# A graph layer and a routed FFN: inputs laid out ahead, a turned adjacency, sums in place, statistics by pairs

### What does this kernel compute?

```python
def gnn(A, X, W, b):                     # per node: max over its first 25 neighbours
    scores = where(A != 0, -arange(N), -inf)
    vals, idx = top_k(scores, 25)
    agg = where(valid, X[idx], -inf).max(axis=2)
    agg = where(degree <= 25, maximum(agg, 0), agg)
    return relu(concat([X, agg]) @ W + b)
def ffn(x, route_id, Wi, bi, Wr, br, Ws, bs, Wo, bo):   # 64 tiles of 128 tokens, one expert each
    h = relu(x @ Wi.T + bi)                             # 128 -> 256
    for l in range(2):
        h = relu(h @ Ws[l].T + bs[l] + h @ Wr[l, e].T + br[l, e] + h)   # 256 x 256, 16 experts
    return h @ Wo.T + bo
x = x + gnn(adj, layernorm(x), ...)
x = x + ffn(layernorm(x), ...)
```

### Which lines change?

x and the output are laid out as [partition, tile, feature]; the weights come turned and shared and routed ones in one array; Wi and Wo come turned; small vectors are gathered in two arrays. A second copy of the adjacency comes turned, without the rows of the hub tiles, so ScalarE makes the ranking's operand straight from the load, and all turning on the chip but that of the left-over rows goes. Each graph has 9 loads (8 turned tiles and the hub tile) in 4 buffers. Eighteen weights are loaded in the first stage, the others into a ring of 16 places as stores end. The shared weights are summed in place (no copies), the routed ones in their ring place. One statistics instruction takes two tiles, interleaved, so that what it gives for even and odd elements is each tile's own result.

```diff
+LOADS = 9
+BUFS = 4
+RING = 16
-    MASK_AT = [[0, 0, 0, 2, 3, 5, 10], [0, 0, 1, 2, 4, 6, 7]]
+MASK_AT = [[0, 1, 2, 3, 4, 5, 6, 7], [8, 9, 10, 18, 21, 23, 28, 31]]
-    RANK_PE = [[10, 14, 18, 22, 22, 23, 23, 24], [17, 20, 22, 24, 27, 30, 37, 38]]
+RANK_PE = [[1, 2, 3, 4, 5, 6, 7, 8], [17, 20, 22, 24, 27, 30, 37, 38]]
-    RANK_ACT = [[19, 19, 22, 27, 27, 27, 30, 32], [17, 21, 24, 26, 27, 30, 37, 39]]
+RANK_ACT = [[2, 3, 4, 5, 6, 7, 8, 9], [17, 21, 24, 26, 27, 30, 37, 39]]
-    TOP_AT = [[5, 7, 8, 14, 15, 21, 22, 24], [12, 12, 12, 15, 17, 18, 21, 26]]
+TOP_AT = [[1, 7, 8, 14, 15, 21, 22, 24], [12, 12, 12, 15, 17, 18, 21, 26]]
-    RANK_DVE = [6, 8, 14, 14, 15, 21, 22, 24]
+RANK_DVE = [2, 3, 4, 5, 6, 7, 8, 9]
+WLOAD_AT = [12] * 18
...
-                        if s > 0:
-                            sp.dma_start_transpose(adjT[:, :, (n % TT) * P:(n % TT + 1) * P], mask[:, n % MASKS, :]
-                                                   ).then_inc(s_turn[n % MASKS], 16)
-                        if i + 4 < IT:
-                            load_adj(s, i + 4)
+                    for jt in at(MASK_AT[s > 0], p - 1):
+                        n = load_number(s, jt) + BUFS
+                        sp.wait_ge(s_mask, s * IT + jt + 1)
+                        if n < B * LOADS:
+                            load_adj(n)
...
+                if s == 0:
+                    for m in at(WLOAD_AT, p):
+                        load_weight(m)
+                for m in range(NW):
+                    if STORES_AT[m] + 1 == s * NP + p and m >= L and m + RING < NW:
+                        load_weight(m + RING)
...
+                    if k == 0 and i == 0:
+                        wait_stores(act)
...
-                    act.activation(mask[:, n % MASKS, :], adj_sb[:, q % 4, :].bitcast(U32), ACT.Sign
+                    if i >= MASKS:
+                        act.wait_ge(s_rank, 2 * (i - MASKS + 1))
+                    act.activation(adjT[:, i % MASKS, :], adj_sb[:, n % BUFS, 0:COLS].bitcast(U32), ACT.Sign
                                    ).then_inc(s_mask, 1)
...
                         if jt == 0:
-                            for i, many in enumerate(turns((s + 1) * TT)):
-                                pe.wait_ge(s_turn[i], 16 * many)
                             if s > 0:
+                                pe.wait_ge(s_norm, s + 1)
+                                pe.wait_ge(s_noderow, s)
...
-                        for jt in range(NG):
-                            mm = pe.transpose(ffn_b[bank(("mask", i))][:, jt * P:(jt + 1) * P],
-                                              mask[:, i % MASKS, jt * P:(jt + 1) * P], identb[:, :])
...
-                            mm = pe.transpose(ffn_ps[bank(("weight", m))][:, (kc * HC + hc) * P:(kc * HC + hc + 1) * P],
-                                              w_in[m % NIN][:, hc, kc * P:(kc + 1) * P], ident[:, :])
...
+            def pair_stats(which, i, b):
+
+                dve.bn_stats(stats[:, which, i:i + 2, :].rearrange("p t s -> p (t s)"),
+                             xs[:, b % 4, i:i + 2, :].rearrange("p t c -> p c t"))
...
-                    dve.tensor_tensor(mv[:, which, :, :], halves[0], halves[1], ALU.add)
-                    step(dve.tensor_tensor(apart[:, which, :], halves[0][:, :, :, 0], halves[1][:, :, :, 0],
-                                           ALU.subtract))
-                    step(dve.scalar_tensor_tensor(out=apart[:, which, :], in0=apart[:, which, :], scalar=C / 4.0,
-                                                  in1=apart[:, which, :], op0=ALU.mult, op1=ALU.mult))
-                    step(dve.tensor_tensor(mv[:, which, :, 1], mv[:, which, :, 1], apart[:, which, :], ALU.add))
-                    dve.tensor_scalar(mv[:, which, :, 1], mv[:, which, :, 1], 1.0 / C, EPS, ALU.mult, ALU.add
+                    dve.tensor_scalar(var[:, which, :], stats[:, which, :, 2], 1.0 / C, EPS, ALU.mult, ALU.add
                                       ).then_inc(s_var, 1)
...
-                    step(dve.tensor_copy(wsI[:, m, :], ffn_ps[bank(("weight", m))][:, :]))
-                    dve.tensor_copy(o, wsI[:, m, :]).then_inc(s_wfold, 1)
...
-                    dve.tensor_tensor(o, ffn_ps[bank(("weight", m))][:, :], wsI[:, (m - L) // NE, :], ALU.add
+                    dve.wait_ge(s_wload[slot(m)], 16 * times(m))
+                    dve.tensor_tensor(ring[slot(m)], ring[slot(m)], wsI[:, (m - L) // NE, :], ALU.add
                                       ).then_inc(s_wfold, 1)
```

More of the change, by code:

```diff
@@ L3 @@
 import concourse.bass as bass
+import numpy as np
 from concourse import mybir
@@ L70, with gnn_ffn_program @@
 AWAYS = 1
-def gnn_ffn_program(nc, x, adj, gnn_W, gnn_b, route_id, Wi, bi, Wr, br, Ws, bs, Wo, bo, out):
-    B, N, C = x.shape
-    IT = N // P
+HUB_LOAD = 2
+MASK_AT = [[0, 1, 2, 3, 4, 5, 6, 7], [8, 9, 10, 18, 21, 23, 28, 31]]
+STATS_AT = [25, 29, 37, 40]
+NORM_AT = [2, 6]
+STD_AT = [2, 5]
+NEWTON_AT = [2, 6]
+XN_AT = [[3, 14, 15, 19], [7, 7, 11, 13]]
+HI_AT = [19, 19]
+RANK_PE = [[1, 2, 3, 4, 5, 6, 7, 8], [17, 20, 22, 24, 27, 30, 37, 38]]
+RANK_ACT = [[2, 3, 4, 5, 6, 7, 8, 9], [17, 21, 24, 26, 27, 30, 37, 39]]
+TOP_AT = [[1, 7, 8, 14, 15, 21, 22, 24], [12, 12, 12, 15, 17, 18, 21, 26]]
+ROWS_AT = [24, 30]
+REDUCE_AT = [[7, 10, 31, 35], [13, 28, 35, 35]]
+SUM_AT = [4, 6]
+SUM_STATS_AT = [5, 6]
+H0_AT = [7, 7]
+XT_PE = 0
+XT_ACT = 1
+HUBT_PE = 2
+HUBT_ACT = 1
+GNN_AT = [3, 4, 5, 5]
+TURN_PE = [13, 14]
+TURN_ACT = [8, 9]
+W_PE = [16, 16, 16, 16]
+W_ACT = [11, 11, 13, 13]
+LAYER_PE = [[17, 18, 19, 22, 22, 23, 27, 27], [27, 28, 29, 32, 32, 36, 37, 38]]
+LAYER_ACT = [[17, 17, 22, 22, 25, 25, 26, 27], [27, 29, 29, 32, 34, 35, 36, 39]]
+OUT_AT = [38, 39]
+Y_AT = [38, 40]
+VERDICT_AT = 37
+SPLIT_AT = 27
+GATHER_AT = [[12, 22, 25, 25, 28, 32, 32, 33, 34, 43, 44, 47, 47, 52, 54, 58, 59, 60, 60, 62, 62, 62, 62, 62,
+    65], [34, 34, 34, 38, 38, 38, 43, 45, 45, 48, 50, 52, 52, 54, 54, 54, 56, 61, 62, 66, 70, 70, 71, 71, 73]]
+FIRST_W_AT = 11
+TOTALS_AT = 37
+COUNT_AT = 43
+SUM_TOTALS_AT = 2
+FLAG_AT = 1
+NUMBER_AT = 3
+LIST_AT = 3
+FIND_AT = 8
+FOUND_AT = 8
+LEFT_ADJ_AT = 14
+LEFT_MASK_AT = 13
+LEFT_TURN_AT = 14
+LEFT_GATHER_AT = [30, 30, 30, 31, 32, 32, 34]
+LEFT_MAX_AT = 40
+LEFT_HI_AT = 41
+LEFT_LO_AT = 40
+ROUTE_AT = 25
+PICK_AT = 30
+ZERO_AT = 24
+SETUP_AT = 11
+FIRST_AT = 11
+RANK_DVE = [2, 3, 4, 5, 6, 7, 8, 9]
+VEC_AT = 24
+WEIGHTS_AT = [NP + p for p in (
+    0, 1, 2, 3, 4, 5, 6, 7, 9, 10, 11, 12, 14, 15, 16, 17, 19, 21, 22, 24, 25, 26, 27, 28, 29, 31, 32, 33,
+    34, 36, 37, 38, 39, 40)]
+STORES_AT = [at_ + 3 for at_ in WEIGHTS_AT]
+WLOAD_AT = [12] * 18
+def gnn_ffn_program(nc, x, adj, adj_turned, gnn_W, vecs, route_id, Wi, Wt, biases, Wo, out):
+    B, _, IT, C = x.shape
+    N = IT * P
     T = B * IT
@@ L79, in gnn_ffn_program @@
     CW = COLS // CHUNKS
-    HID = Wi.shape[0]
+    HID = Wi.shape[1]
     HC = HID // P
-    L, NE = Wr.shape[0], Wr.shape[1]
+    NB, L = biases.shape[0], 2
+    NE = Wt.shape[0] // L - 1
     E1 = NE + 1
-    NB = L * NE + L + 1
     NG = len(CAPS)
     BANK = 512
-    SMALL = 7 + 2 * SPLITS
+    SMALL = 6
     TABROW = N + P
@@ L130, in gnn_ffn_program @@
[L130 to L141, removed]
@@ L165, in gnn_ffn_program @@
-    STORES_AT = [at_ + 3 for at_ in WEIGHTS_AT]
-    x_t = x.rearrange("b (t p) c -> b p t c", p=P)
-    x_rows = x.rearrange("b (t p) c -> (b t) p c", p=P)
     adj_t = adj.rearrange("b (t p) n -> (b t) p n", p=P)
     adj_rows = adj.rearrange("b n m -> (b n) m")
-    out_t = out.rearrange("b (t p) c -> b p t c", p=P)
-    out_rows = out.rearrange("b (t p) c -> (b t) p c", p=P)
+    adj_cols = adj_turned.rearrange("b (t p) n -> (b t) p n", p=P)
     tables = [nc.dram_tensor(f"feature_table{b}", [TABROW, C], F32, kind="Internal").ap() for b in range(B)]
@@ L284, in gnn_ffn_program @@
         hT_flat = hT[:, :, :, :, :].rearrange("p a j t c -> p (a j t c)")
[L285 to L289, removed]
+        ring = [hT_flat[:, i * WROW:(i + 1) * WROW] for i in range(RING - IT)] + [wst[:, i, :] for i in range(IT)]
         bias_in = xnT[0:NB, 2 * HC:3 * HC, :].rearrange("p a c -> p (a c)")
@@ L294, in gnn_ffn_program @@
         ffn_ps = [pb(f"ffn_ps{i}", [P, BANK]) for i in range(2)]
-        ffn_b = [p[:, :].bitcast(BF16) for p in ffn_ps]
         prep_f = [p[:, :].bitcast(F32) for p in prep_ps]
-        inverse = prep_f[1][:, FREE0:FREE0 + 2 * IT].rearrange("p (a t) -> p a t", a=2)
+        inverses = [p[:, FREE0:FREE0 + 2 * IT].rearrange("p (a t) -> p a t", a=2) for p in (ffn_ps[0], prep_f[1])]
         s_memset = sem("s_memset")
@@ L303, in gnn_ffn_program @@
         s_small = sem("s_small")
-        s_wload = [sem(f"s_wload{i}") for i in range(NIN)]
+        s_wload = [sem(f"s_wload{i}") for i in range(RING)]
+        s_wshared = sem("s_wshared")
         s_bias = sem("s_bias")
         s_setup = sem("s_setup")
-        s_wfirst = [sem(f"s_wfirst{i}") for i in range(2)]
-        s_wT = sem("s_wT")
```

(178 more changed lines are left out.)

124 lines of the change are left out of this document (27 added, 97 removed).

### What did one profiled run look like?

The page is one execution under the profiler, slowest core; times in us unless marked ns, Lnnn a source line. Parts: engine busy times, 40 slices in busy tenths (PEclk is TensorE's granted clock), DMA queues, the critical chain, the costliest instruction groups (busy, mean ns, idle before and its releaser), DMA issues.

```text
span 603.0 us, 10787 instructions
## 1 busy us (share of the span) xinstructions
PE 492.9 (82%) x3059; PEld 396.8 (66%) x3060; DVE 504.0 (84%) x991; ACT 415.6 (69%) x801; POOL 406.5 (67%) x380
## 2 busy tenths in 40 slices
PE   2636676697899799979997889889997999799695
PEld 1225455375687668866886578668774978589484
DVE  3889997998898899989998999899999998777401
ACT  5662523468786898689968896799679975673261
POOL 4368653677878887888788768877897789774000
PEclk9558677988999899999999999979998999899798
DMA  9889998978997979696969786969797843285041
GB/s 302 287 242 281 297 294 281 379 172 225 278 331 218 256 177 326 207 277 163 345 178 277 162 274 222 259 200 260 256 251 177 232 144 103 70 215 175 2 140 42
DMA packets 136520, 135.33 MB, mean 224 GB/s; under 512 B 69851, under 2 KB 101764, under 8 KB 136452
## 3 DMA queue, kind: packets, MB, share of 16 engines
q1 hardware_dynamic: 120900, 101.76, 60.2%
q0 software_dynamic: 10240, 23.61, 14.2%
q10 hardware_dynamic: 5312, 9.18, 4.3%
HBM read 101.62 MB, written 17.83 MB: 198 GB/s over the span
## 4 chain that ended last, share of the span: by engine, by line
PE 42%; DVE 22%; issue 12%; POOL 10%; ACT 4%; SPq 4%; DVEq 4%; DMA 1%; POOLq 0%; ACTq 0%
PE slot_ps L982 14%; PE ffn_ps L1070 7%; DVE acc L1236 6%; POOL gath L686 4%; PE ffn_ps L1079 4%; PE ffn_ps L1038 3%; PE ffn_ps L1039 2%; PE ffn_ps L1019 2%; PE ffn_ps L1158 2%; DVE top L1356 2%; PE ffn_ps L951 1%; POOL xnT L722 1%; PE ffn_ps L1055 1%; DMA wst<-folded_weights 1%; PE prep_ps L1098 1%
## 5 line engine op out<-in xcount | busy, mean ns | idle before, releaser
L686 POOL DMA_INDIRECT gath<-feature_table,idx x200 | 201.3, 1007 | 58.6 <-issue 55.6
L982 PE MATMUL slot_ps<-onehot,xsplit 128*128 128x512 f32 (+2 forms) x672 | 194.8, 415 | 39.4 <-DVE acc L1236 39.0
L1236 DVE TENSOR_TENSOR acc<-slot_ps,acc 128x896 f32<-128x896 f32 (+2 forms) x168 | 172.4, 1026 | 11.8 <-PE slot_ps L982 7.8
L982 PEld LDWEIGHTS slot_ps<-onehot,xsplit 128*128 128x128 f32 x672 | 124.6, 208 | 62.4 <-issue 51.6
L1070 PE MATMUL ffn_ps<-hT,wst 128*128 128x128 f32 x1024 | 132.7, 277 | 4.4 <-DMA wst<-folded_weights 3.4
L1070 PEld LDWEIGHTS ffn_ps<-hT,wst 128*128 128x128 f32 x1024 | 126.9, 191 | 11.7 <-DMA wst<-folded_weights 4.3
L809 ACT ACTIVATE hT<-ffn_ps,tile_bias 128x128 f32<-128x128 f32 x256 | 79.5, 367 | 32.9 <-PE ffn_ps L1070 31.6
L820 ACT ACTIVATE rank<-prep_ps 128x448 bf16<-128x448 f32 x120 | 59.2, 546 | 37.7 <-PE prep_ps L1098 29.1
L702 POOL TENSOR_SCALAR onehot<-rank,ranks 128x896 fp32r<-128x896 bf16 x32 | 81.4, 2546 | 1.8 <-PE slot_ps L982 1.1
L722 POOL DMA_INDIRECT xnT<-feature_table,left_idx x56 | 56.2, 1004 | 33.2 <-DVE left_idx L1261 19.0
L903 ACT ACTIVATE mask<-adj_sb 128x1024 bf16<-128x1024 uint32 x56 | 57.4, 1045 | 8.0 <-issue 5.1
(11 more groups left out here) (172 smaller groups left out, 719.2 us busy)
## 6 DMA issues: line engine op xcount, KB each, us to landing
adj_sb<-in_adj_dram SPq DMA_DIRECT2D x64, 512.0 KB, 6.2
wst<-folded_weights SPq DMA_DIRECT2D x128, 256.0 KB, 3.6
folded_weights<-wst ACTq DMA_DIRECT2D x34, 256.0 KB, 5.7
hT<-in_L_ffn_Wr_dram SPq DMA_DIRECT2D x26, 256.0 KB, 7.4
xs<-in_x_dram SPq DMA_DIRECT2D x8, 512.0 KB
feature_table<-xn SPq DMA_DIRECT2D x8, 512.0 KB, 4.8
out_dram<-h SPq DMA_DIRECT2D x16, 256.0 KB, 3.2
gath<-feature_table,idx POOLq DMA_INDIRECT x200
```

The source lines that it names most:

```text
L686: pool.indirect_dma_start(gath[:, j, :], None, tables[b], bass.IndirectOffsetOnAxis(ap=idx[:, b % 2, 0, j:j + 1], axis=0)).then_inc(signal ...
L982: mm = pe.matmul(slot_ps[n % 2][:, c0:c1], rows, onehot[:, unit(n), c0:c1], start=(part == 0), stop=(part == PARTS - 1))
L1236: dve.tensor_tensor(acc[:, 0:cols], slot_ps[n % 2][:, 0:cols], acc[:, 0:cols], ALU.max).then_inc(s_max, 1)
```

### How long did it take before?

| | |
|---|---|
| median of 3 runs | 605.78 us (605.34 to 607.74) |
| span of the profiled execution | 603.0 us |
| PE / DVE / ACT / POOL busy | 492.9 / 504.0 / 415.6 / 406.5 us |
| DMA | 136520 packets, 135.33 MB, 69851 of them under 512 B |
| chain that ended last | PE 42%, DVE 22%, issue 12%, POOL 10% |

### What happened to the run time?

New time over old: 1.0345, so slower.

The changed kernel takes 626.52 us in the median (625.82 to 627.98, 4 runs) against 605.56 us: a ratio of 1.0345, 95% interval 1.0306 to 1.0383. It is slower by 21 us, though it executes 528 instructions fewer and every kind of work that was to go has gone.

What follows compares the result with a forecast made beforehand. It took DVE and the DMA queues together to hold the kernel until the steady stages, with a PE-bound tail unchanged. 605.8 - 4 (first stage) - 7 (second) - 7 (seven steady stages) = 588 us, 8 times in 10 between 573 and 600.

Steps and rivals of the forecast that it cites:

- First stage, 4 us won: First stage: seven 16-bit mask copies, about 4.7 us, leave DVE and weight loads move in; counted as 4 us.
- the way that the prediction named as the strongest to the other side: First stage: 18 weight loads ahead of x take 17 us; stage grows 8 us, later stages return 3: 611 us.
- Second stage, 7 us won: Second stage: copies of about 3 us leave DVE, queues are freed; DVE's 69.8 us becomes about 66, stage 69 us.
- the folds were priced alike from SBUF as from PSUM: Second stage: 30 sums of 0.68 us on DVE now read SBUF twice, at the same price.
- Steady stages, 1 us each: Seven stages: DVE saves about 1.4 us each; the in-order exchange of PE and DVE returns perhaps 1 us each, 7 us.
- the DMA queues hold nobody there: Steady stages: seven transposes leave the queues, but DMA at 0.86 rarely holds anyone, so little comes of it.

### Why was the prediction wrong?

The prediction said 588 us by three gains: 4 us in the first stage, 7 in the second, 1 in each of seven later ones. The kernel took 626.5.

**The main cause** is a table in the diff that the prediction did not read against the trace, so that its sum has no term for it. The masks of a graph in a steady stage, seven ScalarE instructions of 1.04 us at positions 0 to 7, became eight of 0.94 us at positions 8 to 31. ScalarE, busy 52 of 62 us and nowhere named as a bound, has its spare time ahead of position 8, where it waits for the statistics. Behind it its activations pace the FFN's matmuls, so masks put there are paid for: these matmuls waited 26.9 us in all for ScalarE's activations, and 1.0 us before. With the masks back at positions 0 to 7, with eight operand buffers and the hub tile loaded last, the changed kernel took 606.2 us, 20.3 of the 21 us lost, and these waits were 4.3 us. With only three masks moved forward it took 616.6; with the eight buffers alone 621.7. Place, and not the number of buffers, is the larger part. The same table places adjacency loads in SP's queue, and no run moved the masks without them.

**First stage, 4 us won: missed.** Some 6 us of DVE work did go (31.9 to 25.8 us busy), but DVE's first fold comes at 46.3 us in both kernels: it waits 5.0 us for x, which stands behind 18 weight loads in the queue. The step that failed is that less work of DVE ends the stage earlier; what DVE waits for ends it. This is the way that the prediction named as the strongest to the other side; it was right in kind, put the growth of the stage at 8 us where there was none, and did not see the second load behind the weights, the feature table, which holds the first gather until 40.4 us. With the weight loads issued behind both, and late masks, the kernel took 618.9 us, 7.6 us less. Its first fold still came at 46.0 us, as DVE then waited 4.4 us for a small load behind the same weights: the gain came in the two stages after. With these loads behind and all masks early the kernel took 598.3 us.

**Second stage, 7 us won: missed.** The prediction saw that DVE sets this stage, and had DVE's work fall by about 3 us (69.8 less 3 is 66.8, where it wrote about 66). From the first fold to the matmuls that open the third stage, DVE's work rose from 72.5 to 74.6 us and the stage from 79.1 to 80.7. The failed step is that the folds were priced alike from SBUF as from PSUM. Groups of the second stage in the kernel before (first line) and after (busy us, mean ns):

```profile
L1468 DVE TENSOR_TENSOR wst<-ffn_ps,xs 128x512 f32<-128x512 f32 x32 | 21.3, 679 | 0.2 <-issue 0.2
...
L1419 DVE TENSOR_TENSOR hT<-hT,xs 128x512 f32<-128x512 f32 x16 | 13.3, 838 | 0.1
...
L1419 DVE TENSOR_TENSOR wst<-wst,xs 128x512 f32<-128x512 f32 x16 | 11.9, 766 | 0.0
```

These 32 folds took 25.2 us; from PSUM the 32 took 21.3. The 3.9 us more eat the 3 us that the dropped copies saved. Nearly all of it is in three folds. The timeline of DVE shows them, and one of the many others, which took 0.68 us as priced:

```profile
51.96 1.86 DVE L1419 TENSOR_TENSOR hT<-hT,xs 128x512 f32<-128x512 f32 x1
...
59.36 2.01 DVE L1419 TENSOR_TENSOR hT<-hT,xs 128x512 f32<-128x512 f32 x1
...
84.15 0.68 DVE L1419 TENSOR_TENSOR wst<-wst,xs 128x512 f32<-128x512 f32 x1
...
90.79 1.83 DVE L1419 TENSOR_TENSOR wst<-wst,xs 128x512 f32<-128x512 f32 x1
```

And GpSimd's, beside the first and the last two of these (beside the second a one-hot starts at 59.79 us):

```profile
52.26 2.54 POOL L692 TENSOR_SCALAR onehot<-rank,ranks 128x896 fp32r<-128x896 bf16 x1
...
82.93 2.54 POOL L692 TENSOR_SCALAR onehot<-rank,ranks 128x896 fp32r<-128x896 bf16 x1
...
89.71 2.36 POOL L664 TENSOR_TENSOR xsplit<-xn,xsplit 128x1024 fp32r<-128x1024 f32 x1 [3.65 <-ACT xsplit L826]
```

Each long fold overlaps an operation of GpSimd, but the fold at 84.15 us ran inside a one-hot and was not longer. The Trainium skill, "SBUF — State Buffer", section "Summary: rules for kernel authors", says that a VectorE operation with two SBUF inputs and a GpSimd operation that reads SBUF block each other, the later one until the first has ended. The trace agrees in part: the fold at 90.79 us starts during GpSimd's `xsplit` and ends 0.6 us behind it, but the other two long ones end while the one-hot still runs, the one at 84.15 us is not held, and the one-hots keep their 2.5 us. No run isolated this.

The other part of the miss goes with the late gathers and one-hots. With the weight loads issued behind the table and x, DVE's waits for PE in this stage fell from 3.4 to 0.5 us, the 32 folds took 23.0 us, and the stage took 74.6 us: 4.5 of the 7 us came. With all masks early as well it took 77.9 us, from a first fold at 44.6.

**Steady stages, 1 us each: missed, and about half right underneath.** DVE lost 1.4 us of work a stage, as estimated. With the masks early, stages 4 to 8 take 61.6 us in the mean, against 62.0 before: half a microsecond came back, not one. That the DMA queues hold nobody there fits: their share fell from 0.86 to 0.66, and at most this half microsecond came of it. The failed step is the missing term for ScalarE in these stages, where 13.9 us went in stages 4 to 8.

**What stays open.** The 8.3 us that the third stage grew by, from 64.4 to 72.7, are not split by cause. With the weight loads moved behind it took 69.3 us, with all masks early 69.7, but with only three masks early 66.7. One wait that differs is PE's for the experts' weights: 4.1 us in this stage of the kernel after, 3.4 in the kernel before, 4.6 with all masks early, 0.4 with three, and none with the weight loads moved behind, so it is not the whole either. The expert loads stand in SP's queue among adjacency loads that wait for masks (SP waited 29.3 us for one mask): the first was issued 27.5 us into the stage, and 11.4 us with three masks early. No run moved these loads alone.

With the masks early and the weight loads behind the table and x, the third stage takes 66.3 us against 64.4. It begins with a slower TensorE. Windows of PE in the kernel after (first two lines) and before (span, PE busy, granted clock, DMA):

```profile
100.00:127.00 27.00, 14.11 (x43) 0.63 0.78 275
127.00:130.50 3.50, 3.50 (x18) 0.50 0.19 63
...
125.40:129.00 3.60, 3.60 (x27) 1.00 0.47 144
```

The granted clock is 0.50, the lower level of 1.2 GHz, for the first 7 us of the third stage, where the kernel before had 1.00, 2.4 GHz. PE was busy 14.1 of the 27.0 us ahead of it, against 19.2 of 25.4 before. With both moved the first 7 us are at 0.50 too. The 16 matmuls at the start take 3.3 us in place of 1.7. This fits the 1.9 us that are left, but was not tried.

### What carries over to other kernels?

Where engines run in order and instructions are pinned to places, read the places that a diff moves as carefully as the work that it removes: 0.94 us of ScalarE was free in the gap ahead of the statistics and was paid for behind it, on an engine that was busy only 84% of the stage. A bulk load that was moved forward in a queue delayed the loads behind it, the table, x or the totals; put what the next stage starts from ahead of it. Work taken from an engine that waits for another, like the transposes in a stage that VectorE fills, need not shorten the stage: it took 80.7 us against 79.1, and 74.6 once the weight loads were moved back.

### What was not expected of the hardware?

- A 128x512 fp32 sum on VectorE with both inputs in SBUF took 0.68 us in most of 32 cases, as with one in PSUM, and 1.83 to 2.01 us in three that overlapped a GpSimd operation; others that overlapped one were not longer, and why is open. The PSUM form had stayed at a mean of 0.68 us.
- One statistics instruction on two interleaved tiles of 128 took 0.42 us. Four of them back to back took 1.43 us, where the eight on single tiles had taken 1.64. The pair saves little; what fell away in DVE's work of a stage are mostly the small merging operations.
- PE had less work in the second stage, 14.1 us in its last 27.0 against 19.2 in 25.4 before, and the third began at a granted clock of 0.50 for 7 us, against 1.00. That the one led to the other was not tried.
